# Cross attention with one exponential of four heads a chunk, and clears in pieces

## What was changed

In stage B each chunk's two exponentials of 1024 elements become one of 2048, placed behind the next chunk's first copy; it waits for both engines' additions. The clearing of two DRAM tables, two DMAs in one chunk before, becomes 16 DMAs, one every third chunk. The layer norm of the feed-forward block is done in two halves of 8 tiles: the first half, its transposes and the first four split items are placed around the end of stage B, and the order of the items and of the clears behind it changes with that. One scratch area of the split moves to another tile.

```diff
             pool.tensor_tensor(rstd[:, :], rstd[:, :], half_neg[:, 0:1].to_broadcast([P, NT]), ALU.pow).then_inc(ln.rstd, 1)
 
 
-        def pe_turn(pe, n, ln_n, xn):
-
-            for p in range(NT // 2):
+        def ffn_rstd(pool, tiles, n):
+
+            ln = norms[3]
+            at = slice(tiles[0], tiles[-1] + 1)
+            pool.wait_ge(ln.aggr, tiles[-1] + 1)
+            pool.wait_ge(norms[2].xn, tiles[-1] + 1)
+            pool.tensor_scalar(rstd[:, at], meanvar[:, at, 1], EPS, None, ALU.add).then_inc(ln.eps, 1)
+            pool.wait_ge(ln.eps, n)
+            pool.tensor_tensor(rstd[:, at], rstd[:, at], half_neg[:, 0:1].to_broadcast([P, len(tiles)]), ALU.pow).then_inc(ln.rstd, 1)
+
+        def pe_turn(pe, n, ln_n, xn, pairs=range(NT // 2)):
+
+            for p in pairs:
                 pe.wait_ge(norms[ln_n].xn, 2 * p + 2)
                 k = NT // 2 * n + p
                 if p >= 4:
...
                                           xn[:, 2 * p + j, b * P:(b + 1) * P], ident[:, :])
                 mm.then_inc(xT_done, 1)
 
-        def dve_turn(dve, n, weight=None, bias=None):
-            for p in range(NT // 2):
+        def early_turn(dve, p):
+            dve.wait_ge(xT_done, 16 + p + 1)
+            for b in range(2):
+                ins = dve.tensor_scalar(xnT[:, b, p * D:(p + 1) * D], pT[:, p % 2, b * D:(b + 1) * D],
+                                        vec("ln1_w", b), vec("ln1_b", b), ALU.mult, ALU.add)
+            ins.then_inc(xT_ready, 1)
+
+        def ffn_aggregate(dve, tiles):
+            ln = norms[3]
+            for t in tiles:
+                dve.wait_ge(ln.stat, t + 1)
+                dve.bn_aggr(meanvar[:, t, :], stat6[:, t, :]).then_inc(ln.aggr, 1)
+
+        def ffn_norm(dve, tiles, n):
+
+            ln = norms[3]
+            dve.wait_ge(ln.rstd, n)
+            for t in tiles:
+                dve.tensor_scalar(xn[:, t, :], h_sb[:, t, :], meanvar[:, t, 0:1], rstd[:, t:t + 1],
+                                  ALU.subtract, ALU.mult).then_inc(ln.xn, 1)
+
+        def dve_turn(dve, n, weight=None, bias=None, pairs=range(NT // 2)):
+            for p in pairs:
                 k = NT // 2 * n + p
                 dve.wait_ge(xT_done, k + 1)
                 if weight is None:
...
                 yield ("first_pair", slot) if self.last_block(slot) else ("chunk", 0)
                 if self.turn_in(slot) is not None:
                     yield "turn", self.turn_in(slot)
+                if self.masked and slot == self.first[-2] + 1:
+                    yield "early_rstd", None
                 if self.masked and slot:
-                    yield "probs", (slot - 1, 1)
+                    yield "probs", slot - 1
                 yield from (("score", item) for item in self.quarter(slot, 1))
                 yield "chunk", 1
                 yield from (("score", item) for item in self.quarter(slot, 2))
                 if self.masked and not self.last_block(slot):
                     yield "chunk", 2
-                if self.masked and slot:
-                    yield "probs", (slot - 1, 0)
                 if slot >= self.lag:
                     yield "values", slot - self.lag
                 if self.shifts_in(slot) is not None:
...
                 for kind, late, p in steps:
                     n = self.finished(slot, at + late)
                     if n is not None and n % NG == NG - 1:
-                        yield kind, n if p is None else (n, p)
+                        if kind != "norm" or self.causal_keys or n // NG < 2:
+                            yield kind, n if p is None else (n, p)
 
             def program(self):
                 for k, item in enumerate(self.early):
...
                     yield from ((slot, kind, what) for kind, what in self.steps(slot))
                 last = len(BLOCKS) - 1
                 if self.masked:
-                    yield self.chunks, "probs", (self.chunks - 1, 1)
-                    yield self.chunks, "probs", (self.chunks - 1, 0)
+                    yield self.chunks, "probs", self.chunks - 1
                     yield self.chunks, "values", self.chunks - 2
                 yield self.chunks, "values", self.chunks - 1
+                if self.masked:
+                    yield self.chunks, "early_norm", None
+                    for p in range(2):
+                        yield self.chunks, "early_turn", p
                 yield self.chunks, "heads", last
+                if self.masked:
+                    for p in range(2, 4):
+                        yield self.chunks, "early_turn", p
                 yield self.chunks, "headsT", last
+                if self.masked:
+                    yield self.chunks, "norm", last - NG
                 for p in range(len(self.pieces_of)):
                     yield self.chunks, "project", (last, p)
 
...
                         if diagonal:
                             mm = pe.matmul(out[:, 0:P], causal[:, S - P:S], ident_bf[:, :], start=False, stop=True)
                     mm.then_inc(st.scores, 1)
+                if kind == "early_turn":
+                    pe.wait_ge(norms[3].xn, 2 * what + 2)
+                    pe.wait_ge(st.dve_added, st.chunks)
+                    if what >= 2:
+                        pe.wait_ge(xT_ready, 16 + what - 1)
+                    for b in range(2):
+                        for j in range(2):
+                            mm = pe.transpose(pT[:, what % 2, b * D + j * P:b * D + (j + 1) * P],
+                                              xn[:, 2 * what + j, b * P:(b + 1) * P], ident[:, :])
+                    mm.then_inc(xT_done, 1)
                 if kind == "first_pair":
                     n, kt = st.chunk(slot)
                     rows = st.rows(kt)
...
                     else:
                         act.activation(out, scores, ACT.Exp, scale=-1.0).then_inc(st.probs, 1)
                 elif kind == "probs":
-                    at, pair = what
-                    n, kt = st.chunk(at)
-                    out = st.probs_of[0:st.rows(kt), at % 4, 2 * pair:2 * pair + 2, :]
-                    if pair == 1:
-                        act.wait_ge(st.dve_added, at + 1)
-                    elif st.last_block(at):
-                        wait_freed(act, st, "first_pair", at)
+                    n, kt = st.chunk(what)
+                    out = st.probs_of[0:st.rows(kt), what % 4, :, :]
+                    act.wait_ge(st.dve_added, what + 1)
+                    if st.last_block(what):
+                        wait_freed(act, st, "first_pair", what)
                     else:
-                        act.wait_ge(st.pool_added, at + 1)
+                        act.wait_ge(st.pool_added, what + 1)
                     act.activation(out, out, ACT.Exp, scale=-1.0).then_inc(st.probs, 1)
                 elif kind == "values":
                     n, kt = st.chunk(what)
...
                 elif kind == "norm":
                     if st.causal_keys:
                         causal_norm(dve, what // NG)
-                    elif what // NG < 2:
+                    else:
+                        if what // NG == 2:
+                            dve.wait_ge(st.y_full, st.y_at["headsT", len(BLOCKS) - 1] + st.y_num["headsT"])
                         block_norm(dve, what // NG)
+                elif kind == "early_rstd":
+                    ffn_aggregate(dve, range(8))
+                elif kind == "early_norm":
+                    dve.wait_ge(st.pool_added, st.first[-2])
+                    ffn_norm(dve, range(8), 1)
+                elif kind == "early_turn":
+                    early_turn(dve, what)
                 else:
                     y_skip(st, y, kind)
             if st.causal_keys:
                 causal_norm(dve, NQB - 1)
-            else:
-                block_norm(dve, 2)
-                block_norm(dve, 3)
 
         def causal_norm(dve, n):
             ln = norms[N_EXPERTS]
...
                     if r == GH - 1 and u + 2 < TQ * len(BLOCKS):
                         wait_item(sp, st, what)
                         load_mask(sp, u + 2, c)
+                if kind == "values" and what >= 2 * KC and (what - 2 * KC) % 3 == 1 and (what - 2 * KC) // 3 < 16:
+                    i = (what - 2 * KC) // 3
+                    rows = slots_in if i < 8 else y_rows[1:Y_ROWS, :]
+                    width = D + 1 if i < 8 else D
+                    if i == 0:
+                        sp.wait_ge(causal_ready, 4)
+                    sp.dma_start(rows.rearrange("(p s) d -> p s d", p=P)[:, i % 8 * 4:i % 8 * 4 + 4, :],
+                                 empty_slot[:, 0:width].unsqueeze(1).to_broadcast([P, 4, width])).then_inc(zero_out, 16)
                 if kind == "values" and what == 2 * KC:
-                    sp.wait_ge(causal_ready, 4)
-                    sp.dma_start(slots_in.rearrange("(p s) d -> p s d", p=P),
```

(46 more changed lines are left out.)

## The program it belongs to

```python
x = x + attn(layernorm(x))                      # one head, causal
x = x + xattn(ctx, ctx, layernorm(x), mask)     # 16 heads of 16, 1601 keys
x = x + ffn(layernorm(x))                       # 16 causal heads, then top-2 of 16 experts

# xattn
logits = einsum('bhqd,bhkd->bhqk', qh, kh) / sqrt(16)
logits = logits + mask * -1e9
out = einsum('bhqk,bhkd->bhqd', softmax(logits), vh) @ Wo + bo
# ffn, its start
xt = layer_norm(hidden, ln1_w, ln1_b)
q, k, v = (xt @ q_w + q_b) / sqrt(16), xt @ k_w + k_b, xt @ v_w + v_b
```

## Where the time went without the edit

| what | us |
|---|---|
| median of 3 runs | 2101.57 (2099.58 to 2102.33) |
| profiled execution, its own time | 2103.36 |
| its span in the trace | 2101.6 |
| TensorE busy | 1732.8 (82%) |
| VectorE busy | 1396.3 (66%) |
| ScalarE busy | 1156.4 (55%) |
| GpSimd busy | 774.7 (37%) |

### Profiler output for the unedited kernel

How to read it: one execution, slowest core, us unless ns; L and a number is a source line. 1 busy time by engine, 2 the same in 40 slices (tenths; PEclk the granted TensorE clock), 3 DMA queues, 4 the chain that set the end, 5 groups by cost and what they waited for, 6 DMA issues and landing times. The chain is left out here.

```text
span 2101.6 us, 28244 instructions
## 1 busy us (share of the span) xinstructions
PE 1732.8 (82%) x9608; PEld 823.0 (39%) x9608; DVE 1396.3 (66%) x2929; ACT 1156.4 (55%) x1596; POOL 774.7 (37%) x518
## 2 busy tenths in 40 slices
PE   6889778876888888888888678999999996099994
PEld 4556522222322232223221344433333325088883
DVE  5232478977899989998997658888888833211113
ACT  2221126876878887888888225656666671022220
POOL 3046243664567666765662441111001000611110
PEclk9999968998999999999999779999999997599997
DMA  4966253374423342233210141111010002135654
GB/s 156 113 189 257 88 153 110 86 175 143 113 71 80 92 114 64 80 101 96 73 55 1 53 143 54 38 36 34 19 36 10 1 1 87 60 120 189 206 171 152
DMA packets 145297, 200.68 MB, mean 95 GB/s; under 512 B 15517, under 2 KB 117286, under 8 KB 145166
## 3 DMA queue, kind: packets, MB, share of 16 engines
q1 hardware_dynamic: 142094, 193.63, 32.3%
q0 software_dynamic: 3072, 5.40, 0.7%
HBM read 157.74 MB, written 43.92 MB: 96 GB/s over the span
## 5 line engine op out<-in xcount | busy, mean ns | idle before, releaser
L818 DVE CUSTOM_DVE_ANT_0 pS<-pS,k_mem 128x800 f32<-128x800 f32 (+1 forms) x512 | 500.5, 1006 | 87.0 <-PE pS L635 64.6
L771 ACT ACTIVATE probsT_mem<-probsT_mem 128x1024 f32<-128x1024 f32 (+1 forms) x416 | 435.8, 1051 | 30.0 <-DVE probsT_mem L841 28.1
L687 PE MATMUL pV<-probsT_mem,v_aug 128*17 128x512 f32 (+4 forms) x2944 | 368.3, 572 | 2.0 <-ACT probsT_mem L771 1.8
L635 PE MATMUL pS<-k_mem,qm_mem 115*128 115x512 bf16 (+2 forms) x1024 | 277.9, 355 | 101.1 <-DVE xnT L818 87.2
L760 ACT ACTIVATE probsT_mem<-pS 128x1024 f32<-128x1024 f32 (+3 forms) x320 | 273.2, 896 | 150.1 <-PE pS L661 80.2
L971 POOL TENSOR_TENSOR probsT_mem<-probsT_mem,x_mem 128x1024 f32<-128x1024 f32 x120 | 283.5, 2363 | 160.5 <-ACT probsT_mem L758 156.0
L758 ACT ACTIVATE probsT_mem<-pM 128x512 f32<-128x512 f32 (+1 forms) x390 | 232.2, 596 | 88.5 <-PE pM L661 76.0
L971 POOL TENSOR_TENSOR probsT_mem<-probsT_mem,xnT 128x1024 f32<-128x1024 f32 (+1 forms) x75 | 177.1, 2362 | 124.8 <-ACT probsT_mem L758 121.0
L635 PEld LDWEIGHTS pS<-k_mem,qm_mem 115*128 115x128 bf16 x1024 | 67.6, 99 | 369.3 <-DVE xnT L818 233.8
L821 DVE TENSOR_REDUCE x_mem<-pT 128x1 f32<-128x512 f32 x253 | 166.2, 683 | 23.1 <-PE pT L635 22.7
L661 PE MATMUL pS<-qm_mem,k_mem 115*128 115x512 bf16 (+3 forms) x640 | 176.4, 349 | 2.6 <-ACT probsT_mem L760 1.1
(11 more groups left out here) (226 smaller groups left out, 2533.3 us busy)
## 6 DMA issues: line engine op xcount, KB each, us to landing
k_mem<-in_L_ffn_fc_w SPq DMA_DIRECT2D x32, 1024.0 KB, 7.8
k_mem<-mask SPq DMA_DIRECT2D x64, 400.5 KB, 3.2
k_mem<-mask SPq DMA_DIRECT2D x64, 400.0 KB, 3.2
k_mem<-in_mask_1x1xSxS_fk SPq DMA_DIRECT2D x16, 800.5 KB, 4.4
mask<-k_mem SPq DMA_DIRECT2D x16, 800.5 KB, 4.0
xnT<-mask SPq DMA_DIRECT2D x48, 256.0 KB, 3.4
qm_mem<-cq_parts SPq DMA_DIRECT2D x112, 64.0 KB, 3.2
k_mem<-fk_parts SPq DMA_DIRECT2D x112, 64.0 KB, 2.3
```

Source lines behind the costliest of these rows:

```text
L635: mm = pe.matmul(y_bank(st, k)[:, at:end], st.q[0:CROWS, n % 3, r, tq * P:(tq + 1) * P], st.keys[0:CROWS, GH * g + r, start + at:start + e ...
L687: mm = pe.matmul(pV[r * OW:r * OW + VW, off:QB], v_aug[0:rows, kt, GH * g + r, :], st.probs_of[0:rows, what % 4, r, off:QB], start=kt == 0 ...
L771: act.activation(out, out, ACT.Exp, scale=-1.0).then_inc(st.probs, 1)
L818: dve.tensor_tensor_reduce(scores, scores, mask, 1.0, FAR, ALU.add, ALU.min, out)\
```

## A guess before measuring

The prediction took a ring of ScalarE's copy, GpSimd's addition and ScalarE's exponential to bound the cross attention. 218 - 20 - 20 = +178 us, plus 10 us for TensorE's clock, gave 2290 us, range 2245 to 2350.

## On the chip

Run time went up by 8.4%.

The changed kernel takes 2276.89 us, the median of 4 runs (2274.12 to 2280.01), beside 2100.88 us of the kernel before on the same chip: a ratio of 1.0838, with a 95% interval of 1.0819 to 1.0857. It is slower by 176 us.

A forecast was written before the change was run, and what follows sets the result against it.

The forecast's parts named there:

- The ring: Cross attention: copy, GpSimd's addition, single exponential and next copy run in series in every chunk, 5.04 us against 3.92 us.
- The ring's cost: Cross attention: the 195 chunks that GpSimd adds to take 983 us against 765 us, +218 us.
- A single exponential saves ScalarE 0.14 us a chunk: Cross attention: one exponential of 1.96 us replaces two taking 2.10 us; the 0.14 us is lost in ScalarE's wait.
- The clears in pieces save 20 us: Cross attention: clearing in pieces gives back a stall, 46 additions instead of 51 in 200 us, some 20 us less.
- The passage saves 20 us: Cross attention to feed-forward attention: half the norm and turns and four splits overlap the cross attention's end, 20 us less.
- 10 us for TensorE's clock: Cross attention: a TensorE that waits in every chunk may be granted a lower clock, 10 us more.
- The way to the other side: Cross attention: GpSimd's addition runs in about 1.2 us, chunks stay at 3.92 us, both savings stay, 2062 us; faster 0.05.

## Afterwards

### Why the prediction was right, and where its sum was off

The prediction said slower, 2290 us, in 2245 to 2350; the kernel takes 2276.89 us beside 2100.88 before. The main cause is a ring between ScalarE and GpSimd: with the exponential put behind the next chunk's second copy, and nothing else changed, the kernel takes 2085.3 us.

**The ring, the main cause: right.** The prediction said that the single exponential over four heads waits for GpSimd's mask addition while it stands in ScalarE's program ahead of the copy that releases GpSimd's next addition, so that copy, addition, exponential and copy run in series in every chunk, in 5.04 us. The trace shows 0.71 + 2.36 + 0.10 + 1.81 = 4.98 us, repeated to within 0.03 us in nine steps of ten. With the exponential moved behind that copy, and nothing made smaller, the kernel takes 2085.3 us: that one move gives back 191.6 us. With the addition halved to 1.27 us (in heads 0 and 1 half the queries get no mask), and the place and the exponential as in the change, it takes 2108.27 us. So it is neither the length of the exponential nor its place by itself, but that the whole addition lies between the copy and the exponential, and the exponential ahead of the next copy.

**The ring's cost: oversized by 13 us.** The prediction took 218 us, 195 chunks at 5.04 against 3.92. From first to last addition the kernel before takes 784.41 us, of which 19.3 are the stall of the clears (796.61 us with whole clears less 777.29 with pieces, in two kernels that both have the exponential behind the copy), so 765.1; after, 969.67. That is 205 us: the mean step was 5.00 us and not 5.04, it was 3.94 without the ring and not 3.92, and there are 194 steps, not 195. Of these 205 us, 192.4 are the ring (969.67 less the 777.29 us with the exponential behind the copy) and 12.2 remain without it.

**A single exponential saves ScalarE 0.14 us a chunk: the size was wrong, and without the ring it costs too.** The prediction set 2.10 us of two operations against 1.96 of one, and took the saving as lost in ScalarE's wait. Where two of 1024 elements stand back to back in the last block of the kernel before, the pair takes 2.00 us, less than twice 1.05, because they overlap; one of 2048 takes 1.91, so 0.09 us is all there was. With the exponential behind the second copy, where it waits 0.0 us for GpSimd, first to last addition still took 12.2 us longer than with two exponentials on either side of that copy (both with whole clears). A likely reason is that the long operation makes copies wait: from 335 to 1110 us TensorE's matmuls for heads 0 and 1 waited 7.6 us for these copies, and 0.0 in the kernel before. No run changed this alone, so it is not shown. The Trainium skill, in Perfetto Trace Analysis, section Optimizing Scalar/DVE Operations, says that grouping can help where the engine is saturated, and that breaking instructions up may let work end sooner where ScalarE is not saturated but causes bubbles on other engines. The traces agree with the second half: after the grouping ScalarE was busy 128.59 of 200 us and TensorE waited 198.4 us in the whole kernel for its copies, where it had waited 2.0 us before; with the exponential cut in two at the same place the kernel took 2139.88 us.

**The clears in pieces save 20 us: right.** Two kernels that differ by the clears alone (both with the exponential behind the second copy) take 2104.71 and 2085.3 us, 19.4 us apart. In the kernel before, TensorE is busy for 3.44 of the 20 us from 460 to 480 us, while the DMA engines carry the clears; from 400 to 500 us VectorE's reductions wait 19.4 us for the loads of their mask rows:

```profile
460.00:480.00 20.00, 3.44 (x19) 0.86 (x18) 2.14 (x5) 4.30 (x6) 4.52 (x2) 0.71 1.09 327
```

```profile
L818 DVE CUSTOM_DVE_ANT_0 pS<-pS,k_mem 128x800 f32<-128x800 f32 (+1 forms) x53 | 51.7, 1010 | 23.3 <-DMA k_mem<-mask 19.4 <-PE pS L635 3.5
```

In the two kernels that differ by the clears alone, this wait for loads from 400 to 500 us is 18.0 us with whole clears and does not appear with the pieces.

**The passage saves 20 us: half of it.** The prediction took half the norm and its transposes and four of the 16 split items (queries and keys cut into bf16 parts) as overlapped with the end of the cross attention. From the last addition to the first score of the causal attention it is 125.78 us before and 115.26 after, 10.5 less. The step that failed is that overlapped work shortens the passage by its own length, and the four items were not overlapped at all. ScalarE's timeline of before and after shows the first and the fifth split item:

```profile
1191.53 0.69 ACT L241 ACTIVATE x_mem<-pS,vecs 128x512 f32<-128x512 f32 x1 [33.16 <-PE pS L222]
...
1198.82 0.69 ACT L241 ACTIVATE x_mem<-pS,vecs 128x512 f32<-128x512 f32 x1 [0.45 <-PE pS L222]
```

```profile
1350.88 0.69 ACT L241 ACTIVATE x_mem<-pS,vecs 128x512 f32<-128x512 f32 x1 [7.45 <-PE pS L222]
...
1371.30 0.69 ACT L241 ACTIVATE x_mem<-pS,vecs 128x512 f32<-128x512 f32 x1 [14.01 <-PE pS L222]
```

Counted from the last addition (1118.35 and 1301.35 us) the first item comes at 73.2 us before and at 49.5 after. But the second half of the norm and its transposes still stand between the fourth and the fifth item, and ScalarE waits 14.01 us there: the fifth comes at 70.0 us after, and at 80.5 before. Of the 23.7 us of head start 10.5 are left, and from the fifth item to the first score both kernels take 45.31 us. That the four items do not overlap the cross attention shows on TensorE, in the kernel after: it starts them when VectorE's last addition of the output projection (L918) releases them:

```profile
1348.88 7.11 PE L222 MATMUL pS<-xnT,w_sb 128*128 128x512 f32 x16 [0.82 <-DVE x_sb L918]
```

**10 us for TensorE's clock: wrong.** The granted clock did fall, from 1.00 to 0.91 of full speed (a mean of moments at full and at half speed) in the window from 600 to 800 us, where TensorE's busy time fell from 168.13 to 147.98 us. The windows before and after, with busy time of TensorE's matmuls and weight loads, VectorE, ScalarE and GpSimd, then the clock:

```profile
600.00:800.00 200.00, 168.13 (x1009) 55.77 (x1008) 183.84 (x323) 169.84 (x228) 129.40 (x71) 1.00 0.34 92
```

```profile
600.00:800.00 200.00, 147.98 (x767) 43.64 (x766) 150.97 (x267) 128.59 (x132) 104.86 (x58) 0.91 0.29 81
```

It cost nothing that shows: each turn of the ring is full with ScalarE, GpSimd and their handoffs, and its 4.98 us hold no time of TensorE. In the kernel after the clock is 1.00 from 600 to 650 us and 0.85 from 750 to 800, and the typical step is 4.98 us in both.

**The way to the other side did not come.** It needed GpSimd's addition to run in about 1.2 us when VectorE is less pressed. VectorE's busy time fell from 183.84 to 150.97 of 200 us, and the addition took 2359 ns instead of 2363. Even with an addition of 1.27 us, measured with half the elements, the kernel takes 2108.27 and not 2062 us. About half of the difference, 23 us, is gone when the exponential is moved behind the copy and the addition is whole again (2085.3 us): a ring just under the mean chunk still lengthens the chunks that are shorter than it. The rest is near the 12.2 us that the change costs without the ring and the 9.5 us that the passage did not save.

The errors of the sum are 13 us too much for the ring, 10 too much for a clock that cost nothing, and 9.5 too much taken off for the passage. The last partly cancels the others, so that 2290 us lies only 13 us above the 2276.89 measured is in part luck.

### What to carry to other kernels

Before an operation is merged or moved in an in-order engine's program, follow its wait once around: if the other engine's work that it waits for is released by something that stands behind it, the durations add up in every step, and work with a whole chunk of slack becomes the pace. Compare the ring's sum not with the mean step but with the short ones, for a ring is a floor under each step: with two exponentials of 1024 elements ahead of the copy, a ring of 4.07 us made the mean step 4.27 us, where it is 3.94 without a ring, and the chunks no longer make up for one another. Here the repair is to put the operation behind the release, which gave 191.6 us back with the same work, and left the kernel 16 us below the one before, about what the clears in pieces save.

### What the runs showed of the hardware that was not expected

GpSimd's addition on 128 partitions took 2.36 us for 1024 elements and 1.27 us for 512; an estimate from these two is 2.1 ns an element and 0.2 us on top. Its mean was 2363 ns in the kernel before, where VectorE was busy 183.84 of the 200 us from 600 to 800, and 2359 ns in the kernel after, where it was busy 150.97. With 65 partitions instead of 128 it took 2.36 us as well. The Trainium skill, GPSIMD Engine Reference, section 3.1, gives 4497 ns for an addition of 2048 elements. No run here has that length; an estimate from the two durations above, 2.36 us + 1024 x 2.13 ns = 4.54 us, agrees with it.

The ring of ScalarE and GpSimd ran like a metronome, 4.96 to 4.99 us in 72 of 79 steps from 600 to 1000 us, while in windows of 50 us the granted clock went from 0.85 to 1.00 and the busy share of the DMA engines from 0.21 to 0.37. Such an even step in a kernel whose steps were 2.62 to 6.15 us is itself a sign that one closed ring sets the pace.
